# Expert outputs of the last layer scattered to token order, and residual and weights folded into the blocks of the first

**Trace summary.** The page is one execution under the profiler, slowest core; times in us unless marked ns, Lnnn a source line. Parts: engine busy times, 40 slices in busy tenths (PEclk is TensorE's granted clock), DMA queues, the critical chain, the costliest instruction groups (busy, mean ns, idle before and its releaser), DMA issues.

```text
span 1602.8 us, 27908 instructions
## 1 busy us (share of the span) xinstructions
PE 1236.6 (77%) x11404; PEld 960.4 (60%) x11404; DVE 769.5 (48%) x1442; ACT 436.6 (27%) x773; POOL 349.3 (22%) x684
## 2 busy tenths in 40 slices
PE   7997199957888993798878897798899965139970
PEld 5776199945678993555556565576777754025440
DVE  2874122234353444326666674523879767601114
ACT  0433011113521221534343433312333332011111
POOL 2000411110031111425566663100000000131004
PEclk9997599977989997778999998899999986569995
DMA  9100878840056884000000000102000023039951
GB/s 384 40 2 1 294 250 308 302 139 1 20 213 220 307 310 170 4 1 1 1 2 1 1 3 1 57 0 89 2 2 2 2 90 151 32 111 413 420 237 47
DMA packets 45844, 185.63 MB, mean 116 GB/s; under 512 B 6289, under 2 KB 23343, under 8 KB 33818
## 3 DMA queue, kind: packets, MB, share of 16 engines
q1 hardware_dynamic: 39706, 172.48, 28.8%
q0 software_dynamic: 6016, 11.43, 2.0%
HBM read 161.60 MB, written 27.08 MB: 118 GB/s over the span
## 4 chain that ended last, share of the span: by engine, by line
PE 59%; DVE 19%; issue 7%; POOL 6%; ACT 4%; DMA 4%; SPq 1%; POOLq 0%; DVEq 0%; ACTq 0%
PE PS L1121 6%; PE PS L1700 5%; PE PS L851 3%; PE PS L1133 3%; PE PS L2838 3%; PE PS L1711 2%; DVE arena L691 2%; PE PS L308 2%; PE PS L837 2%; PE PS L506 2%; DVE acc L2490 2%; PE PS L2009 1%; PE PS L2130 1%; PE PS L2878 1%; PE PS L2141 1%
## 5 line engine op out<-in xcount | busy, mean ns | idle before, releaser
L1064 POOL DMA_INDIRECT outputs<-arena x48 | 48.5, 1010 | 243.9 <-DVE arena L1299 125.0
L2960 POOL DMA_INDIRECT rows<-arena x20 | 19.4, 968 | 363.6 <-DVE arena L3093 357.8
L2086 PE MATMUL PS<-acc,arena 121*64 121x127 f32 x512 | 39.4, 303 | 30.5 <-DVE acc L2490 30.5
L1172 ACT ACTIVATE arena<-PS 128x512 f32<-128x512 f32 x26 | 15.5, 597 | 161.9 <-PE PS L1121 161.9
L851 PE MATMUL PS<-hP,ring 128*128 128x296 f32 x192 | 54.7, 430 | 5.6 <-DVE hP L244 5.6
L1121 PE MATMUL PS<-arena,ring 128*128 128x128 f32 x448 | 57.1, 284 | 0.7 <-DVE arena L1287 0.7
L608 ACT ACTIVATE arena<-PS 128x592 f32<-128x592 f32 x48 | 31.8, 664 | 92.0 <-PE PS L542 91.9
L530 PE MATMUL PS<-arena 128*37 128x296 f32 x384 | 56.9, 419 | 0.0
L1121 PEld LDWEIGHTS PS<-arena,ring 128*128 128x128 f32 x448 | 55.8, 200 | 1.7 <-issue 1.0
L691 DVE RECIPROCAL arena<-PS 128x148 f32<-128x148 f32 x48 | 51.8, 1078 | 10.1 <-PE PS L564 9.9
L2086 PEld LDWEIGHTS PS<-acc,arena 121*64 121x64 f32 x512 | 32.0, 152 | 37.8 <-issue 24.0
(11 more groups left out here) (516 smaller groups left out, 3143.4 us busy)
## 6 DMA issues: line engine op xcount, KB each, us to landing
ring<-in_ffn SPq DMA_DIRECT2D x24, 1536.0 KB, 8.2
wA<-in_ffn SPq DMA_DIRECT2D x12, 1536.0 KB, 9.0
spare<-in_ffn SPq DMA_DIRECT2D x12, 1536.0 KB, 8.4
ring<-in_experts SPq DMA_DIRECT2D x8, 1024.0 KB, 8.4
wA<-in_experts SPq DMA_DIRECT2D x8, 1024.0 KB, 12.5
hP<-in_experts SPq DMA_DIRECT2D x16, 512.0 KB, 14.6
ring<-in_experts SPq DMA_DIRECT2D x8, 512.0 KB, 10.1
arena<-in_experts SPq DMA_DIRECT2D x4, 1024.0 KB, 10.5
```

The lines of the kernel that those rows point to most:

```text
L1064: po.indirect_dma_start(inp["outputs"], bass.IndirectOffsetOnAxis(ap=to[:, b:b + 1], axis=0), ye[:, b % 2, :], None, bounds_check=2 * NT - ...
L2086: mm = pe.matmul(PS[half(e), 2 + i, (h // 2) * NR:(h // 2 + 1) * NR], gs_L[0:NJ, p % 2, i, h * M:(h + 1) * M], gs_A[0:NJ, i, h % 4, h // 4 ...
```

**Starting point.**

| | before |
|---|---|
| median of 3 runs | 1603.97 us |
| profiled execution, its own time | 1604.57 us |
| its span | 1602.8 us |
| TensorE busy | 1236.6 us (77%) |
| VectorE busy | 769.5 us (48%) |
| ScalarE busy | 436.6 us (27%) |
| GpSimd busy | 349.3 us (22%) |
| TensorE busy from 1550 us to the end | 6.41 us of 53 |

**Task.**

```python
def _layernorm(x, axis=-1, eps=1e-05):
    m = jnp.mean(x, axis=axis, keepdims=True)
    v = jnp.var(x, axis=axis, keepdims=True)
    return (x - m) / jnp.sqrt(v + eps)
...
# the form of the mixtures, in short:
# layer 0:  8 experts, top 2; y = sum_k w[t,k] * down(silu(x @ Wg[e]) * (x @ Wu[e]))
# layer 1: 16 experts, top 4, and a shared expert
# layer 3: 32 experts, top 2, with a capacity of int(1.25 * 1184 / 32) tokens each,
#          and an adapter for each pair of experts; y = sum_k w[t,k] * (expert + 0.05 * adapter)
# each: x = layernorm(x + y)
```

**Modification.** In layer 3 the scattered rows carry two more columns, the token's number and the slot base of its first expert. From them VectorE computes for each slot the row of `outputs` (first or second choice of a token), the loop scatters each pair's result there from GpSimd, and plain loads fetch all rows in token order. GpSimd's loop is written out in full, and its clearing of the two row tiles leaves; VectorE clears one tile instead. The normalization before layer 3's router writes to the compact tile directly, which takes the copies to it away.

In layer 0 the row of a token carries its two weights, and the tokens are kept halved; each block's evacuation multiplies by the slot's weight and adds half the token, so that the two rows of a token sum to residual and experts together. In layers 0 and 1 the normalization takes a square root on ScalarE and a reciprocal on VectorE, and the scaling of the rows goes to ScalarE.

```diff
+    parts["pair_slot"] = SP * (2 * np.arange(16)[None, :] + r[:, None] // SP)
...
-                    if layer in (0, 2):
+                    if layer in (0, 2, 6):
                         ins = v.tensor_tensor(xc[:, k, sl], xc[:, k, sl], rs[:, sl], ALU.mult)
...
-                pe.wait_ge(router_dve, ROUTE["out%d" % h])
+                pe.wait_ge(router_act, ROUTE["out%d" % h])
...
-                a.activation(x1[0:n, i, :], PS[0:n, i % 7, 0:D], ACT.Copy).then_inc(r_x_evac, 1)
+                a.activation(x1[0:n, i, :], PS[0:n, i % 7, 0:D], ACT.Identity, bias=zcol[0:n, 0:1],
+                             scale=0.5).then_inc(r_x_evac, 1)
...
-            for h in range(2):
-                cols = c1[:, 3 * h + 2, 0:len(HALVES[h])]
-                a.wait_ge(router_dve, ROUTE["spread%d" % h])
-                act_then(a.activation(cols, cols, ACT.Ln, scale=1.0 / D, bias=epscol[:, 0:1]))
-                a.activation(cols, cols, ACT.Exp, scale=-0.5).then_inc(router_act, 1)
+            for h, tiles in enumerate(HALVES):
+                scale_rows_act(h, tiles, y1[0], c1, ROUTE)
...
+        def scale_rows_act(h, tiles, X, c, route):
+
+            a = nc.scalar
+            lo, m = tiles[0][0], len(tiles)
+            shift, spread = [c[:, 3 * h + x, 0:m] for x in (0, 2)]
+            a.wait_ge(router_dve, route["spread%d" % h])
+            a.activation(spread, spread, ACT.Sqrt, scale=1.0 / D, bias=epscol[:, 0:1]).then_inc(router_act, 1)
+            a.wait_ge(router_dve, route["scale%d" % h])
+            for i, n in tiles:
+                ins = a.activation(X[:, i, :], X[:, i, :], ACT.Identity, bias=shift[:, i - lo:i - lo + 1],
+                                   scale=spread[:, i - lo:i - lo + 1])
+            ins.then_inc(router_act, 1)
+
+        def row_statistics_dve(h, tiles, X, bn, c, route):
+
+            v = nc.vector
+            lo, m = tiles[0][0], len(tiles)
+            for i, n in tiles:
+                ins = v.bn_stats(bn[:, i, :], X[:, i, :])
+            dve_then(ins)
+            even, odd = [bn[:, lo:lo + m, 3 * x:3 * x + 3] for x in range(2)]
+            apart, mean, spread = [c[:, 3 * h + x, 0:m] for x in range(3)]
+            v.tensor_tensor(apart, even[:, :, 1], odd[:, :, 1], ALU.subtract)
+            v.tensor_tensor(mean, even[:, :, 1], odd[:, :, 1], ALU.add)
+            dve_then(v.tensor_tensor(spread, even[:, :, 2], odd[:, :, 2], ALU.add))
+            dve_then(v.tensor_tensor(apart, apart, apart, ALU.mult))
+            v.scalar_tensor_tensor(out=spread, in0=apart, scalar=D / 4.0, in1=spread, op0=ALU.mult,
+                                   op1=ALU.add).then_inc(router_dve, 1)
+            v.wait_ge(router_act, route["root%d" % h])
+            dve_then(v.reciprocal(spread, spread))
+            v.scalar_tensor_tensor(out=apart, in0=mean, scalar=-0.5, in1=spread, op0=ALU.mult,
+                                   op1=ALU.mult).then_inc(router_dve, 1)
...
-                v.tensor_reduce(wt1[:, k, :], gt1, AX, ALU.add)
+                v.tensor_reduce(X1[:, :, D + 2 + k], gt1, AX, ALU.add)
...
+                        second, w0, w1 = to1[:, 0, lo:hi], xb1[:, lo:hi, D + 2], xb1[:, lo:hi, D + 3]
+                        v.scalar_tensor_tensor(out=ws1[:, 0, lo:hi], in0=second, scalar=0.0, in1=w0, op0=ALU.is_equal,
+                                               op1=ALU.mult)
+                        dve_then(v.tensor_tensor(ws1[:, 1, lo:hi], second, w1, ALU.mult))
+                        dve_then(v.tensor_tensor(ws1[:, 0, lo:hi], ws1[:, 0, lo:hi], ws1[:, 1, lo:hi], ALU.add))
...
-                v.tensor_copy(xt1[:, b % 2].rearrange("q k n -> q (k n)"), PS[:, 6 + b % 2, 0:D]).then_inc(ex_x_ready, 1)
+                v.tensor_scalar(xt1[:, b % 2].rearrange("q k n -> q (k n)"), PS[:, 6 + b % 2, 0:D], 2.0, None,
+                                ALU.mult).then_inc(ex_x_ready, 1)
...
-                v.tensor_copy(ye1[:, b % 2, :], PS[:, 5, 0:D]).then_inc(ex_out, 1)
+                v.scalar_tensor_tensor(out=ye1[:, b % 2, :], in0=PS[:, 5, 0:D], scalar=ws1[:, 0, b:b + 1],
+                                       in1=xb1[:, b, 0:D], op0=ALU.mult, op1=ALU.add).then_inc(ex_out, 1)
...
-                normalize_rows(h, tiles, x1, bn1, c1, outputs_loaded(h, 0), y1, wt1, ROUTE["scale%d" % h])
+                lo, m = tiles[0][0], len(tiles)
+                v.wait_ge(*outputs_loaded(h, 0))
+                dve_then(v.tensor_tensor(y1[0][:, lo:lo + m], y1[0][:, lo:lo + m], y1[1][:, lo:lo + m], ALU.add))
+                row_statistics_dve(h, tiles, y1[0], bn1, c1, ROUTE)
...
-                normalize_rows(h, tiles, x3, bn3, rc3, outputs_loaded(h, 1), y3, None, ROUTE3["scale%d" % h])
+                lo, m = tiles[0][0], len(tiles)
+                v.wait_ge(*outputs_loaded(h, 1))
+                for k in range(2):
+                    dve_then(v.tensor_tensor(x3[:, lo:lo + m], x3[:, lo:lo + m], y3[k][:, lo:lo + m], ALU.add))
+                row_statistics_dve(h, tiles, x3, bn3, rc3, ROUTE3)
...
-            def store_rows(J):
-
-                sp.wait_ge(ex_out, NBA + J + 1)
-                sp.dma_start(inp["yrows"][J * P:(J + 1) * P, :], ye[:, J % 2, :]).then_inc(ye_stored[J % 2], 16)
...
-                if J:
-                    if J - 1 + DEEP < NPAIR:
-                        pair_down(J - 1 + DEEP)
-                    store_rows(J - 1)
-            store_rows(NPAIR - 1)
+                if J and J - 1 + DEEP < NPAIR:
+                    pair_down(J - 1 + DEEP)
+            load_outputs(y_rows, NBA + NPAIR)
...
-            pe.wait_ge(router_dve, ROUTER["compact"])
...
-            def body(i):
-                for z in range(DEEP):
-                    J, y = DEEP * i + z, z % 2
-                    if late(J, 2):
-                        po.wait_ge(ad_up, J - 1)
-                    src = xe[:, bass.ds(po.snap(J * D) if not isinstance(J, int) else J * D, D)]
-                    po.tensor_copy(ex_x[:, y].rearrange("q k n -> q (k n)"), src).then_inc(ex_x_ready, 1)
-                if isinstance(i, int):
-                    for k in range(2):
-                        pool_then(po.memset(y_rows[k], 0.0))
-
-            ex_loop(po, body)
-            for y in range(2):
-                po.wait_ge(ye_stored[y], 16 * NPAIR // 2)
-            for h, tiles in enumerate(HALVES):
-                for i, n in tiles:
-                    for k in range(2):
-                        po.indirect_dma_start(y_rows[k][0:n, i, :], None, inp["yrows"],
-                                              bass.IndirectOffsetOnAxis(ap=rows_at[0:n, k, i:i + 1], axis=0),
-                                              bounds_check=NPAIR * P - 1, oob_is_err=False).then_inc(y_gathered[h], 16)
+
+            def scatter_rows(J):
+                po.wait_ge(ex_out, NBA + J + 1)
+                po.indirect_dma_start(inp["outputs"], bass.IndirectOffsetOnAxis(ap=to7_i[:, J:J + 1], axis=0),
+                                      ye[:, J % 2, :], None, bounds_check=2 * NT - 1,
+                                      oob_is_err=False).then_inc(ye_scattered[J % 2], 16)
+
+            for J in range(NPAIR):
+                if J >= 2:
+                    po.wait_ge(ad_up, J - 1)
+                po.tensor_copy(ex_x[:, J % 2].rearrange("q k n -> q (k n)"),
+                               xe[:, J * D:(J + 1) * D]).then_inc(ex_x_ready, 1)
+                if J >= 2:
+                    scatter_rows(J - 2)
+            for J in range(NPAIR - 2, NPAIR):
+                scatter_rows(J)
...
-            for k in range(KD):
-                for g in range(NG):
-                    ins = v.tensor_copy(compact(xc[:, k, g * GN:(g + 1) * GN]), hgroup(k, g))
-            ins.then_inc(router_dve, 1)
+            v.memset(y_rows[1][:, NTL - 1, :], 0.0)
...
+            dve_then(v.scalar_tensor_tensor(out=t8, in0=rank, scalar=1.0, in1=bcast(const("slot_base"), 0, NTL),
+                                            op0=ALU.is_equal, op1=ALU.mult))
+            v.tensor_copy(XW[:, :, D], const("token_no"))
+            v.tensor_reduce(XW[:, :, D + 1], t8, AX, ALU.add).then_inc(router_dve, 1)
...
+            for x in range(4):
+                v.wait_ge(xg_loaded[x], 48)
+            address_outputs_dve(xg[:, :, D:D + 2], const("pair_slot"), to7, to7_i)
...
-                    v.wait_ge(ye_stored[y], 16 * (J // 2))
+                    v.wait_ge(ye_scattered[y], 8 * NBA + 16 * (J // 2))
...
-                normalize_rows(h, tiles, X, bn7, c7, (y_gathered[h], 16 * 2 * len(tiles)), y_rows, rows_w, ROUTER["scale%d" % h])
+                normalize_rows(h, tiles, X, bn7, c7, outputs_loaded(h, 2), y_rows, rows_w, ROUTER["scale%d" % h])
```

More of the change, by code:

```diff
@@ L969, in tower @@
         ROUTE = {name: n + 1 for names in (
-            ("psum_zeroed", "shifted", "marked", "experts", "indices", "spread0", "out0", "spread1", "out1"),
-            ("logits", "prefixes", "turned_back"), ("exponentials", "scale0", "scale1"))
```

(55 more changed lines are left out.)

**After the run.** The kernel now needs 1.8% less time.

The changed kernel takes 1575.79 us (median of 4 runs, 1574.43 to 1576.90) against 1603.94 us before (median of 4 runs): 28.15 us less, a ratio of 0.9822 with a 95% interval of 0.9804 to 0.9839. The forecast was 1578 us. Beside the later runs the kernel before took 1603.84 and 1604.26 us, so their times can be set against 1575.79 us to within about 0.3 us.

What follows compares the result with a forecast made beforehand. It took waits through DMA, GpSimd, VectorE and ScalarE at the ends of layers 0, 1 and 3's experts, not TensorE, as the limit there; savings and added operations summed to minus 26 us, predicting 1578 us, range 1570 to 1588.

Steps and rivals of the forecast that it cites:

- Layer 3's end: End of layer 3's experts: scatter and plain loads replace 20 gathers, kernel ends at 1591.3, minus 11.5 us.
- Layer 3's loop: Layer 3's loop of pairs: the store that waited 14.94 us behind weights leaves that queue, minus 1 us.
- the risk in the other direction: Layer 3's pairs: scatters slow GpSimd's copies or land late, every pair waits 2 us more, plus 32 us; slower 0.02.
- Layer 0's end: End of layer 0's experts: wide additions save 5.3 us, and the normalization part about 4 us more.
- The additions: Layer 0's end: per half two weighted sums of 2.08 us become one addition of 1.5 us, minus 5.3 us.
- The part of normalization: Layer 0's end: 1.28 us table load leaves each half, ScalarE scales while VectorE reads, about minus 4 us.
- Layer 1's end: End of layer 1's experts: only the table load and scaling part applies, minus 3.5 us.
- The copies in front of the router: Before layer 3's router: copies of 1.88 us go away.
- the added address operations: Layer 3: two or three added operations for the slots' tokens and the addresses, about 1 us.
- The 0.5 us feared in front of layer 0's first block: Before layer 0's first block: a few added operations cost about 0.5 us.

Runs made afterwards that it cites:

- folding put back: Changed kernel (1575.8 us) with layer 0's weights and residual again added behind the loads, two weighted sums per half instead of one wide addition: 1582.69 us, ratio 0.9867.

**Why the prediction was right.**

The measured gain of 28.15 us was forecast as 26 us. Its main cause is layer 3's end: 20 indirect gathers, which GpSimd issued 1.3 us apart behind the last block, gave way to one scatter and six plain loads. The stretch from the last evacuation to the end of the kernel shrank from 45.6 to 34.3 us. With layer 3's path alone put back the kernel took 1589.8 us, 14.0 us more than the changed one; with the scatters kept and only the loads turned back into 20 gathers it took 1588.05 us, 12.3 us more. So it is the issues that cost the end its time, and not the order of the rows in memory or the store.

Point by point:

- Layer 3's end was put at minus 11.5 us, by pricing the new path with the same steps of layer 0 (0.74 us of issue, 2.12 us of scatter, 5.97 us of load). It came to minus 11.4; the steps took 2.25 and 6.01 us here. A step that the kernel already takes elsewhere, with the same shape, was the best price for a new one.
- Layer 3's loop was put at minus 1 us, and is 1.8 us shorter. The store of 128 KB took 12.1 us from issue to landing beside expert weights and 1.69 us after them (a scatter from GpSimd's queue, of about 51 KB, took 5.4 beside them). It held up evacuations and then TensorE: with layer 3's path put back TensorE waited three times, 2.7 us in all, and the loop took 125.0 us against 122.6. Of GpSimd's additional issues, the risk in the other direction (2 us for every pair), no effect is seen: GpSimd still idles 3.7 to 8.7 us before each scatter between the pairs.
- Layer 0's end was put at about minus 9.3 us and came to minus 8.6. The additions were right (5.3 forecast; with them alone put back the end was 5.35 us longer and the kernel 6.9). The part of normalization was sized at 4 us and is 3.2: ScalarE takes 2.57 us to scale five tiles where VectorE took 1.70, and in the second half nothing covers that.
- Layer 1's end: minus 3.5 us forecast, minus 3.2 found. With the normalization of both layers put back the two ends were 3.2 us longer each and the kernel took 1583.21 us, 7.4 more. The split between its two halves follows from the run with only the scaling on VectorE, whose ends were 0.9 us longer each: about 2.3 us per layer come from the table loads and the second activation, and 0.9 from scaling on ScalarE while VectorE reads the other half.
- The copies in front of the router and the added address operations were put at minus 1.9 and plus 1 us. The stretch became 1.3 us shorter; with the address operations taken out again it was 1.2 us shorter still. So the copies gave 2.5 us, of which their own rows explain 1.9; the rest was not tried alone. The 0.5 us feared in front of layer 0's first block do not show: its rows are loaded at 351.9 us in both kernels.

What the sum had left out is that the time of unchanged code varies between profiled executions. From layer 0's turn back to layer 1's rows the changed kernel lost 2.6 us, at a granted clock of 0.89 instead of 0.91; from layer 1's turn back to the normalization before layer 3's router it won 4.2 us, at 0.93 instead of 0.92. Together they gave 1.7 us that no edit paid for. One moment of the first stretch can be pointed at; for the second none was singled out. Eight matmuls of layer 1's last block took 1.98 us before at full clock, and in the changed kernel 3.54 us, in a window with a granted clock of 0.59 (1.2 GHz is 0.5, 2.4 GHz is 1). The chain and the window of the changed kernel (its columns: stretch and length, busy us and instructions of TensorE, its weight loads, VectorE, ScalarE and GpSimd, granted clock, DMA share, GB/s), behind the chain of the kernel before:

```profile
614.53 1.98 PE PS L1711 x8
```

```profile
606.46 3.54 PE PS L1748 x8
...
606.00:610.00 4.00, 3.53 (x8) 2.32 (x8) 0.32 (x1) 0.00 (x0) 0.97 (x1) 0.59 0.01 0
```

TensorE had waited 2.3 us for VectorE just before them, in both kernels. The same eight matmuls took 3.58 us in the kernel with layer 3's path put back and 1.98 us in the one with gathers instead of plain loads, and both have the changed kernel's code up to there. In the three other kernels they took 1.98 us (normalization put back), 3.64 us (folding put back) and 3.67 us (only the scaling put back), after the same wait. The first stretch took 257.3 to 258.1 us in the three kernels with 1.98 us and 259.4 to 262.4 us in the four others. So the edits alone do not decide it.

So the agreement of 26 and 28 is partly luck: 1.7 us of the profiled gain lie where no edit was made, while executions of one and the same kernel differ by 2.5 us (the changed one, 1574.43 to 1576.90) to 7.8 us (the one with the normalization put back, 1581.64 to 1589.41). The stages with edits gained 26.3 us, and that is what the forecast was made of; its misses there are under 1 us each and partly cancel. Each kernel was profiled in one execution, so it stays open whether an edit moves the clock's changes at all or only chance from one execution to the next does.

**What to carry to other kernels.**

Price a new path by the same steps elsewhere in the trace, and count issues as well as bytes: on GpSimd 20 gathers are 20 times 1.3 us at the end of a kernel, while one scatter per block inside the loop cost nothing that can be seen here, where each block leaves GpSimd idle for several us. Look at how long a small store takes beside bulk weight loads in its queue (12.1 us here, 1.69 without them), and whether an evacuation waits for it. When an edit is worth less than about 5 us of 1600, compare the stretch that it changes and not the kernel's time, since the same instructions elsewhere shift by as much, and look at more than one execution.

**What was not expected of the hardware.**

Three kernels with the same code up to 1290 us differed by 4.3 us in one stretch of 260 (258.1 to 262.4 us; the kernel before took 257.3) in step with the mean granted clock (0.91 to 0.88). Eight matmuls after the same wait of 2.3 us ran in 1.98 us in three kernels and in 3.54 to 3.67 us in four, also where the code up to them was the same. And 20 indirect gathers issue 1.3 us apart whether they move 0.75 MB or 2.47 MB.
